# A fused recurrence, LayerNorm and 8-expert MoE kernel: expert tiles taken in the order of the first token's column, and groups of 512 tokens finished inside the expert loop

## What was changed

A tile's place in the loop is now given by the column in which its first token lies, over all experts; a small table on DVE, one matmul on PE and a copy produce for each place a code, eight times the tile's number plus its expert. SP reads the code from SBUF into a register for each transfer of up weights and for each transfer of rows, whose address is now also dynamic. In this order a token group's rows have all been through the loop some tiles after its last column was begun, so each of the first seven groups is loaded by SP inside the loop. The normalisation moves to ACT, gain, offset, product and sum of whole groups to DVE, and the first six groups are stored inside the loop as well; the last two are finished behind it, the last in halves. The sums through PE are gone.

```diff
-    STD_AFTER = (1, 5, 9)
-    PE_GROUPS, DVE_GROUPS = (0, 1, 2, 4, 5, 6), (3, 7)
+    STD_AFTER = (1, 5)
+    NORM_AT, MUL_AT, SUM_AT = 6, 12, 18
+    LOAD_AT, STORE_AT = 15, 21
+    LAST = NB - 1
...
-    xs_dram = nc.dram_tensor("sorted_rows", (NTILE * P, RW), F32, kind="Internal").ap()
+    xs_dram = nc.dram_tensor("sorted_rows", ((NTILE + 1) * P, RW), F32, kind="Internal").ap()
...
+        def tiles_until(g):
+
+            return min(CH * (g + 1) + E - 1, NTILE)
+
+        def gates_out(eng, g):
+
+            for r in range(GRING):
+                eng.wait_ge(gate_out[r], 16 * ((tiles_until(g) - r + GRING - 1) // GRING))
...
-            def expert_weights(t, e):
+            def expert_weights(t):
                 if t >= URING:
                     sp.wait_ge(up_done, t - URING + 1)
-                sp.dma_start(up_t[:, t % URING, :], up_dram[:, bass.ds(e[t % 8], H)]).then_inc(upw_ld[t % URING], 16)
-
-            sp.wait_ge(tex_ready, 1)
-            e = experts(sp, 0)
+                e = (tile_code(sp, t) & (E - 1)) * H
+                sp.dma_start(up_t[:, t % URING, :], up_dram[:, bass.ds(e, H)]).then_inc(upw_ld[t % URING], 16)
+
+            def sorted_tile(t):
+                if t >= XRING:
+                    sp.wait_ge(xsT_ready, t - XRING + 1)
+                row = (tile_code(sp, t) >> 3) * P
+                sp.dma_start(xs_in[:, t % XRING, :], xs_dram[bass.ds(row, P), :]).then_inc(xs_ld[t % XRING], 16)
+
+            def load_group(g):
+                gates_out(sp, g)
+                sp.dma_start(gate_in[:, g, :, :], gate_v[g]).then_inc(gate_ld[g][0], 16)
+
+            def store_group(g):
+                sp.wait_ge(group_sum, g + 1)
+                sp.dma_start(out_dram[g], x_sb[:, g, :, :]).then_inc(stored, 16)
+
+            sp.wait_ge(coderow_ready, 1)
             for t in range(URING):
-                expert_weights(t, e)
+                expert_weights(t)
             sp.wait_ge(sorted_out, 16 * NT)
             sp.wait_ge(carry_ready, 4)
-
-            for t in range(NTILE):
-                if t >= XRING:
-                    sp.wait_ge(xsT_ready, t - XRING + 1)
-                sp.dma_start(xs_in[:, t % XRING, :], xs_dram[t * P:(t + 1) * P, :]).then_inc(xs_ld[t % XRING], 16)
-                if t >= XRING:
-                    u = t - XRING + URING
-                    if u % 8 == 0:
-                        e = experts(sp, u // RING)
-                    expert_weights(u, e)
-            for u in range(NTILE - XRING + URING, NTILE):
-                if u % 8 == 0:
-                    e = experts(sp, u // RING)
-                expert_weights(u, e)
-
-            for r in range(GRING):
-                sp.wait_ge(gate_out[r], 16 * ((NTILE - r + GRING - 1) // GRING))
-            for bb in range(NB):
-                sp.dma_start(gate_in[:, bb, 0:HV, :], gate_v[bb][:, 0:HV, :]).then_inc(gate_ld[bb][0], 16)
-
-            for bb in range(NB):
-                if bb in PE_GROUPS:
-                    sp.wait_ge(pe_sum, PE_GROUPS.index(bb) + 1)
-                    sp.dma_start(out_dram[bb], x_sb[:, bb, :, :]).then_inc(stored, 16)
-                else:
-                    for h in range(2):
-                        r = slice(h * HV, (h + 1) * HV)
-                        sp.wait_ge(dve_sum, 2 * DVE_GROUPS.index(bb) + h + 1)
-                        sp.dma_start(out_dram[bb][:, r, :], x_sb[:, bb, r, :]).then_inc(stored, 16)
-            sp.wait_ge(stored, 16 * (NB + len(DVE_GROUPS)))
+            for t in range(XRING):
+                sorted_tile(t)
+
+            for s in range(NTILE + CH):
+                if s + XRING < NTILE:
+                    sorted_tile(s + XRING)
+                if s + URING < NTILE:
+                    expert_weights(s + URING)
+                g, r = divmod(s - LOAD_AT, CH)
+                if r == 0 and 0 <= g < LAST:
+                    load_group(g)
+                g, r = divmod(s - STORE_AT, CH)
+                if r == 0 and 0 <= g < LAST - 1:
+                    store_group(g)
+
+            gates_out(sp, LAST)
+            sp.dma_start(gate_in[:, LAST, 0:HV, :], gate_v[LAST][:, 0:HV, :]).then_inc(gate_ld[LAST][0], 16)
+            store_group(LAST - 1)
+            sp.wait_ge(group_sum, LAST + 1)
+            sp.dma_start(out_dram[LAST][:, 0:HV, :], x_sb[:, LAST, 0:HV, :]).then_inc(stored, 16)
+            sp.wait_ge(stored, 16 * (NB + 1))
...
             inverse_std(0)
+            inverse_std(1)
...
+            def row_norm(g, j):
+
+                n = (g // HALF * CH + j) * HALF + g % HALF
+                act.wait_ge(fnmr_ready, 2 * (g // HALF) + 2)
+                S.activation(s_sb[:, g, j, :], s_sb[:, g, j, :], ACT.Identity, bias=fnmr[:, n:n + 1],
+                             scale=frstd[:, n:n + 1]).then_inc(rownorm_ready, 1)
...
-
-            for i, bb in enumerate(PE_GROUPS):
-                act.wait_ge(added, i + 1)
-                S.copy(x_sb[:, bb, :, :], ps_out[i][:, :].rearrange("p (j d) -> p j d", j=CH)).then_inc(pe_sum, 1)
+                if NORM_AT <= t < NORM_AT + NT:
+                    row_norm(*divmod(t - NORM_AT, CH))
+
+            gates_out(act, LAST)
+            act.dma_start(gate_in[:, LAST, HV:CH, :], gate_v[LAST][:, HV:CH, :]).then_inc(gate_ld[LAST][1], 16)
+            act.wait_ge(group_sum, LAST + 2)
+            act.dma_start(out_dram[LAST][:, HV:CH, :], x_sb[:, LAST, HV:CH, :]).then_inc(stored, 16)
...
+            def negative_mean(pair):
+                n = slice(2 * pair * HALF, 2 * (pair + 1) * HALF)
+                dve.wait_ge(frstd_ready, 2 * (pair + 1))
+                V.scalar_tensor_tensor(out=fnmr[:, n], in0=fmv[:, n, 0], scalar=-1.0, in1=frstd[:, n],
+                                       op0=ALU.mult, op1=ALU.mult).then_inc(fnmr_ready, 1)
...
+            def group_gain(g):
                 dve.wait_ge(row_ready, 2)
-                dve.wait_ge(frstd_ready, k + 1)
-                link(V.scalar_tensor_tensor(out=s_blk(k)[:, q, :], in0=s_blk(k)[:, q, :], scalar=fmv[:, n, 0:1],
-                                            in1=g_row[:], op0=ALU.subtract, op1=ALU.mult))
-                last = V.scalar_tensor_tensor(out=s_blk(k)[:, q, :], in0=s_blk(k)[:, q, :], scalar=frstd[:, n:n + 1],
-                                              in1=b_row[:], op0=ALU.mult, op1=ALU.add)
-                if q == HALF - 1:
-                    last.then_inc(affine_ready, 1)
+                dve.wait_ge(rownorm_ready, CH * (g + 1))
+                mark(V.tensor_tensor(s_sb[:, g, :, :], s_sb[:, g, :, :], over_j(g_row), ALU.mult))
+
+            def group_offset(g):
+                settle()
+                mark(V.tensor_tensor(s_sb[:, g, :, :], s_sb[:, g, :, :], over_j(b_row), ALU.add))
+
+            def group_product(g):
+                settle()
+                dve.wait_ge(gate_ld[g][0], 16)
+                mark(V.tensor_tensor(s_sb[:, g, :, :], s_sb[:, g, :, :], gate_in[:, g, :, :], ALU.mult))
+
+            def group_add(g):
+                settle()
+                V.tensor_tensor(x_sb[:, g, :, :], x_sb[:, g, :, :], s_sb[:, g, :, :], ALU.add).then_inc(group_sum, 1)
...
+            def tile_order():
+                dve.wait_ge(const_ready, 1)
+                link(V.tensor_scalar(tile_b[:], tile_b[:], 7, None, ALU.logical_shift_right))
+                by_n = tile_b[:].rearrange("p e n -> p n e")
+                mark(V.tensor_tensor(begun[:], by_n[:, 1:NT + 1, :], by_n[:, 0:NT, :], ALU.subtract))
+                link(V.scalar_tensor_tensor(out=code[:], in0=by_n[:, 0:NT, :], scalar=float(E),
+                                            in1=e_code[:].unsqueeze(1).broadcast_to([P, NT, E]),
+                                            op0=ALU.mult, op1=ALU.add))
+                link(V.tensor_tensor_scan(order[:].rearrange("p n e -> p (n e)"), tab[:, 1, 0:1].broadcast_to([P, E * NT]),
+                                          begun[:].rearrange("p n e -> p (n e)"), 0.0, ALU.mult, ALU.add))
+                link(V.tensor_tensor(order[:], order[:], begun[:], ALU.mult))
+                link(V.scalar_tensor_tensor(out=code[:], in0=order[:], scalar=tile_no[:, 0:1], in1=code[:],
+                                            op0=ALU.is_equal, op1=ALU.mult))
+                V.tensor_reduce(code_col[:], code[:].rearrange("p n e -> p (n e)"), AX_X, ALU.add).then_inc(code_ready, 1)
+
             def expert_table():
-                dve.wait_ge(filled, 16 * (RING + 1))
-                dve.wait_ge(const_ready, 1)
-                link(V.tensor_tensor(tcmp, tile_at[:].unsqueeze(2).broadcast_to([P, NTILE, E - 1]),
-                                     starts[:].unsqueeze(1).broadcast_to([P, NTILE, E - 1]), ALU.is_ge))
-                link(V.tensor_reduce(tex_f[:].rearrange("p m i -> p (m i)")[:, 0:NTILE], tcmp, AX_X, ALU.add))
-                link(V.tensor_tensor(tex_f[:], tex_f[:], eights[:].unsqueeze(1).broadcast_to([P, NWORD + 1, RING]),
-                                     ALU.mult))
```

(129 more changed lines are left out.)

## The computation

```python
# x: (16, 256, 128) f32, 4096 tokens of 128; 8 experts, hidden size 512
xn = layernorm(x)
s = lru_block(xn)                 # linear recurrence over time, two small matmuls with gelu, then LayerNorm * ln_g + ln_b
logits = xn @ Wg + bg
one_hot = one_hot(argmax(logits), 8)
h = gelu(einsum('td,edh->eth', xn, W1))
y = einsum('eth,ehd->etd', h, W2)
g = silu(einsum('etd,te->td', y, one_hot))
out = x + s * g
```

## The kernel as it stood

| | before |
|---|---|
| median of 3 runs | 186.67 us (185.64 to 188.31) |
| the profiled execution | 183.96 us |
| its span | 182.2 us |
| busy: PE, DVE, ACT, POOL | 164.6, 117.0, 82.1, 108.1 us |
| chain that ended last: PE, POOL, DMA, DVE, issue, ACT, SP queue | 77%, 6%, 5%, 3%, 3%, 2%, 1% |
| DMA | 29.01 MB, mean 159 GB/s |

### Its profile

The page is one execution under the profiler, slowest core; times in us unless marked ns, Lnnn a source line. Parts: engine busy times, 40 slices in busy tenths (PEclk is TensorE's granted clock), DMA queues, the critical chain, the costliest instruction groups (busy, mean ns, idle before and its releaser), DMA issues.

```text
span 182.2 us, 3889 instructions
## 1 busy us (share of the span) xinstructions
PE 164.6 (90%) x1123; PEld 138.5 (76%) x1123; DVE 117.0 (64%) x435; ACT 82.1 (45%) x174; POOL 108.1 (59%) x175
## 2 busy tenths in 40 slices
PE   0188999999999999999899999999999999998771
PEld 0087999888743578754899999999999999972560
DVE  2978667899999994136765656656566565310491
ACT  3779975100074631457544444544445444430141
POOL 6889988267778777782038687754544545462000
PEclk9999999999999999999999999999999999999697
DMA  6999970001111112814276766677676665001996
GB/s 193 356 295 254 247 293 7 0 30 45 45 45 45 54 56 66 263 64 107 79 232 198 211 202 203 193 209 219 188 222 214 201 197 161 29 27 45 289 338 249
DMA packets 26692, 29.01 MB, mean 159 GB/s; under 512 B 3616, under 2 KB 18594, under 8 KB 26544
## 3 DMA queue, kind: packets, MB, share of 16 engines
q1 hardware_dynamic: 21936, 23.24, 44.2%
q0 software_dynamic: 2272, 4.27, 6.6%
q10 hardware_dynamic: 2464, 1.25, 2.4%
HBM read 19.75 MB, written 9.45 MB: 160 GB/s over the span
## 4 chain that ended last, share of the span: by engine, by line
PE 77%; POOL 6%; DMA 5%; DVE 3%; issue 3%; ACT 2%; SPq 1%; POOLq 0%
PE bank L1202 19%; PE bank L1215 18%; PE bank L1012 6%; PE bank L1014 6%; PE bank L1013 6%; PE bank L1135 4%; PE bank L1128 3%; DMA xn<-gate_rows 3%; PE bank L1112 3%; PE bank L1191 2%; PE bank L1145 2%; PE bank L1030 2%; POOL xn L472 2%; PE bank L1029 2%; PE bank L1242 2%
## 5 line engine op out<-in xcount | busy, mean ns | idle before, releaser
L557 POOL DMA_INDIRECT gate_rows<-rot,token x39 | 38.3, 982 | 37.6 <-DVE rot L949 31.7
L543 POOL DMA_INDIRECT sorted_rows<-xn,slot x32 | 33.7, 1054 | 13.9 <-issue 9.4
L1202 PE MATMUL bank<-xsT,up_t 128*128 128x128 f32 x312 | 41.3, 276 | 0.4 <-issue 0.3
L1215 PE MATMUL bank<-down_w,hT 128*128 x312 | 41.2, 276 | 0.2 <-issue 0.2
L1202 PEld LDWEIGHTS bank<-xsT,up_t 128*128 128x128 f32 x312 | 37.9, 192 | 0.9 <-DVE token L943 0.9
L1215 PEld LDWEIGHTS bank<-down_w,hT 128*128 128x128 f32 x312 | 37.9, 192 | 0.4 <-issue 0.4
L704 ACT ACTIVATE hT<-bank 128x512 f32<-128x512 f32 x39 | 23.3, 597 | 28.1 <-PE bank L1202 28.1
L949 DVE SCALAR_TENSOR_TENSOR rot<-th,bank 128x128 f32<-128x128 f32 x39 | 11.2, 287 | 30.0 <-ACT th L707 30.0
L646 ACT ACTIVATE blk<-bank,obias 128x512 f32<-128x512 f32 x8 | 5.5, 686 | 27.4 <-PE bank L1112 18.6
L707 ACT ACTIVATE th<-bank 128x128 f32<-128x128 f32 x39 | 10.8, 277 | 12.7 <-PE bank L1215 11.2
L919 DVE SCALAR_TENSOR_TENSOR s_sb<-s_sb,frstd,b_row 128x128 f32<-128x128 f32 x32 | 11.3, 352 | 1.1
(11 more groups left out here) (203 smaller groups left out, 317.8 us busy)
## 6 DMA issues: line engine op xcount, KB each, us to landing
up_t<-w_dram SPq DMA_DIRECT2D x39, 256.0 KB
xs_in<-sorted_rows SPq DMA_DIRECT2D x39, 66.0 KB, 3.3
sorted_rows<-fill SPq DMA_DIRECT2D x4, 594.0 KB, 9.1
x_sb<-x_dram SPq DMA_DIRECT2D x8, 256.0 KB, 3.8
down_w<-w_dram SPq DMA_DIRECT2D x1, 2048.0 KB, 12.7
out_dram<-x_sb SPq DMA_DIRECT2D x6, 256.0 KB, 2.7
xn<-gate_rows SPq DMA_DIRECT2D x8, 128.0 KB, 5.5
xn<-gate_rows ACTq DMA_DIRECT2D x8, 128.0 KB, 5.6
```

Source lines behind the costliest of these rows:

```text
L543: G.indirect_dma_start(out=xs_dram, out_offset=bass.IndirectOffsetOnAxis(ap=slot[:, n:n + 1], axis=0), in_=xn[:, n, :], in_offset=None).th ...
L557: G.indirect_dma_start(out=gate_dram, out_offset=bass.IndirectOffsetOnAxis(ap=token[:, t:t + 1], axis=0), in_=gate[:, t % GRING, :], in_of ...
L1202: last = mm(ps_up[t % 2][:, c * P:(c + 1) * P], up_t[:, t % URING, c * P:(c + 1) * P], xsT[:, t % 2, :], start=True, stop=True)
L1215: last = mm(dst, hT[:, t % RING, c * P:(c + 1) * P], down_w[:, bass.ds(e + c * D, D)], start=(c == 0), stop=(c == HC - 1))
```

## Timing with the edit

The kernel now needs 10.9% more time.

The kernel became slower: 205.76 us, the median of 4 runs (204.52 to 208.78), against 187.49 us (185.64 to 188.75) before; the ratio is 1.109, with a 95% interval of 1.101 to 1.116.

A forecast was written before the change was run, and what follows sets the result against it. The prediction took PE to bound the expert loop at 1.87 us a tile. The end gives back about 8 us, the later start leaves net 3 to 5, SP and DMA lose 3 to 7: near zero, 188.5 us, range 179 to 200.

The forecast's parts named there:

- the price of one read: On SP in the expert loop: one register read with its arithmetic costs an estimated 0.1 to 0.4 us.
- the mechanism: In the expert loop: SP, at 1.6 to 2.2 us a tile plus group transfers, falls slightly behind PE's 1.87.
- strongest way to slower: In the expert loop: a register read of 0.4 us makes SP set a pitch near 2.4 us; time about 199 us.
- the forecast's own sum: SP per tile: two dynamic issues with reads 1.6 to 2.2 us, group loads and stores about 0.3 more in most of the loop.
- Contention: In the loop: gates and results added to DMA at a share of 0.70; with SP's lag, 3 to 7 us lost.
- The start: Ahead of the loop: weights and rows wait for the new code row; first up matmul comes 3 to 5 us later.
- The end: Behind the loop: only one group remains, about 7.5 us instead of the 15.7 us serial chain; about 8 us back.

## Looking back

### Why the time went up instead of staying about the same

**The main cause: SP's issuing became the bound of the expert loop, through a register read for each transfer.** After the change SP reads a code from SBUF before each of the 78 loads of rows and weights. A pair of loads then took SP 2.31 us, and 2.72 us with the group transfers in between, where PE needs 1.87 us a tile; the loop grew from 72.6 to 96.2 us. With the reads taken out it was back at 73.7 us, and the kernel took 183.88 us instead of 205.76; there the rows' addresses were fixed again, the tiles came in the old order, and the groups loaded x in place of their gates. With the reads alone, and the rows' addresses made from them, added to the kernel before, in its old order, that one rose from 186.64 to 201.89 us. With one read per tile instead of two it was 191.31 us, a gain to which the rows sent ahead of the weights at the start also contributed 4 us.

**Where the forecast failed: the price of one read.** The forecast had the mechanism (SP a little behind PE, and slower if the read is dear) but put one read with its arithmetic at 0.1 to 0.4 us and expected 3 to 7 us to be lost in the loop, for 188.5 us in all and at most 200; the loop lost 23.6. Its strongest way to slower, a read of 0.4 us and a time of about 199 us, is what came, at a higher price still. It divided the 1.0 us between the old table and the first issue among one read and the unpacking of eight numbers, and gave too much to the unpacking. Measured, a load of weights took SP 1.17 us with a read ahead of it and 0.60 us without, so the read costs 0.57 us. With that price the forecast's own sum (two issues of 0.6 us, two reads, 0.3 to 0.4 us for groups) is 2.3 us a tile without and 2.7 with groups, which is what the trace shows.

The trace of before already held the split, and the forecast did not use it. The line of SP's five register reads there has three operations (ns: least, median, longest):

```profile
L344 SPq TENSOR_LOAD <-tex x5: 272/273/459, 70.7 to 139.8; - x5
L344 SPq FUSED_REGOPS  x5: 152/155/181, 71.2 to 140.1; - x5
L344 SPq SEQ_ASSERT  x5: 18/18/29, 71.4 to 140.3; - x5
```

Together they are 0.45 us at the median without the gaps between them, above the forecast's upper bound. After the change the same three take 0.27, 0.15 and 0.02 us. SP's slack could be read too: before, a pair of loads took 1.17 us where SP did not wait (weights asked for at 89.19 and 90.36 us), against PE's 1.87, which leaves 0.7 us a tile; two reads take more. The Trainium skill (Runtime: NRT & Kernel Launch, section Instruction fetch mechanics) puts one register load at about 200 ns; the load alone took 0.27 us here, from SBUF, and is only about half of what a read cost, so that figure by itself is no guide to the price.

**Contention was feared and did not come.** The forecast counted part of the loss to DMA, already at a share of 0.70. With the reads out the loop ran with group loads and stores of the same size at a share of 0.88, and PE had no gap. What the group transfers cost came through SP's issuing: without them, with all reads kept, the loop was 5.5 us shorter and the kernel took 200.61 us.

**The start was understated.** The forecast said 3 to 5 us later; measured from the end of the LayerNorm statistics ahead of the loop to the first up matmul it is 5.9 us (10.1 us against 4.1). The table is written only at 87.5 us, so the weights leave at 88.7 instead of 71.7, and the first rows are asked for behind them, at 93.4. With the reads alone added to the kernel before, whose table was early, the stretch stayed at 4.1 us. With the reads taken out it was still 10.0 us, but there the table came 1.1 us later and the rows took 3.7 us to land, so how much the reads ahead of the rows cost here stays open. With one read per tile and the rows of tile 0 sent first it fell to 6.0 us.

**The end was right.** About 8 us were forecast to come back, and 8.7 us did: 13.2 us from the loop's last tanh to the end instead of 21.9. With the reads taken out this is what remains, against the late start, and the kernel is 1.4% faster than before (0.980 to 0.992), though with tiles in the old order of rows and with other bytes loaded for the groups.

**PE's clock is not the cause.** After the change the granted clock was 0.66 from 90 to 100 us, behind the wait for the first rows, and 0.83 up to 120, a mean of the two levels, 1.2 and 2.4 GHz. PE made this up: from 123.7 us on, at a granted clock of 1.00, it waited for weights again. With the reads out the clock was 0.66 from 90 to 100 us too, though 1.00 behind that, and the loop took 73.7 us; and with the reads alone in the kernel before it was 1.00 from 100 to 180 us, and the loop took 90.5 us.

### What to carry to other kernels

Before putting work on a queue that issues transfers, count that engine's time per loop step as one would for PE: issues, register reads and waits one after another, against the step's bound. Its slack is the wait that the trace shows for it (20.9 us before, 1.9 us after); once it is used up, each further read is paid at full price at every step. The price of such a read can be looked up in the trace of the kernel before, at the source line of one that is already there. Read control values packed, one read for several steps, and send the first tile's data ahead of what can wait.

### What was not expected of the hardware

A register read from SBUF on SP took 0.57 us of its time, nearly as long as a whole issue of a transfer without one (0.60 us). The load is 0.27 us of it, a register operation and an assertion at the same line 0.15 and 0.02, the rest gaps; the arithmetic of the address comes on top, as two operations of 0.03 and 0.05 us for the weights. And DMA at a mean share of 0.88 over 20 us did not hold up PE.
